# One count per group on TensorE in the edge stage of a graph network layer

**Trace summary.** How to read it: one execution, slowest core, us unless ns; L and a number is a source line. 1 busy time by engine, 2 the same in 40 slices (tenths; PEclk the granted TensorE clock), 3 DMA queues, 4 the chain that set the end, 5 groups by cost and what they waited for, 6 DMA issues and landing times.

```text
span 495.1 us, 7321 instructions
## 1 busy us (share of the span) xinstructions
PE 465.1 (94%) x1946; PEld 344.3 (70%) x1947; DVE 390.5 (79%) x558; ACT 309.9 (63%) x585; POOL 276.7 (56%) x296
## 2 busy tenths in 40 slices
PE   1299999999999999999989999999999999999994
PEld 0035666666666666666668888888888898888884
DVE  7956999998889989899875777779989756752565
ACT  5745788897979989899926555566665673023000
POOL 5677787778777777778204455245653551520242
PEclk9999999999999999999999999999999999999998
DMA  7967988777788777876357332434531140220122
GB/s 262 349 195 236 342 269 294 230 232 217 232 248 274 240 241 232 244 243 180 102 184 265 101 104 92 170 95 140 153 101 65 42 128 1 85 86 0 44 85 85
DMA packets 31698, 85.25 MB, mean 172 GB/s; under 512 B 4880, under 2 KB 5216, under 8 KB 31648
## 3 DMA queue, kind: packets, MB, share of 16 engines
q0 software_dynamic: 12688, 41.17, 27.4%
q1 hardware_dynamic: 18960, 43.52, 26.6%
HBM read 72.08 MB, written 5.25 MB: 156 GB/s over the span
## 4 chain that ended last, share of the span: by engine, by line
PE 41%; DVE 20%; POOL 13%; issue 10%; DMA 6%; ACT 6%; ACTq 1%; DVEq 0%; POOLq 0%; SPq 0%
POOL rows L601 10%; PE ps_u L1345 9%; PE ps_u L1347 8%; PE ps_u L1346 8%; DVE msg_lo L1126 8%; DVE z L1120 7%; PE ps_t L1345 3%; PE ps_t L1347 3%; PE ps_t L1346 3%; DMA rows<-gather_table,src_idx 3%; PE ps_t L1483 2%; ACT msg_hi L802 2%; DMA w_raw<-in_W 2%; PE ps_u L1358 2%; ACT apart L725 1%
## 5 line engine op out<-in xcount | busy, mean ns | idle before, releaser
L601 POOL DMA_INDIRECT rows<-gather_table,src_idx x153 | 163.9, 1071 | 46.6 <-issue 44.5
L802 ACT ACTIVATE msg_hi<-z 128x1024 fp32r<-128x1024 f32 (+1 forms) x79 | 82.8, 1049 | 25.4 <-DVE z L1120 24.0
L619 POOL TENSOR_TENSOR var_eps<-mv,eps_t 128x1 f32<-128x1 f32 x40 | 21.5, 537 | 133.5 <-ACT squares L874 76.1
L1126 DVE SCALAR_TENSOR_TENSOR msg_lo<-z,msg_hi 128x1024 fp32r<-128x1024 f32 (+1 forms) x79 | 95.3, 1209 | 0.0
L1120 DVE TENSOR_TENSOR z<-ps_u,rows 128x1024 f32<-128x1024 f32 (+1 forms) x53 | 64.3, 1213 | 16.7 <-DMA rows<-gather_table,src_idx 5.3
L1380 PE MATMUL ps_t<-msg_lo,onehot 128*128 128x512 f32 x157 | 69.1, 440 | 1.0 <-DVE msg_lo L1126 0.9
L1362 PE MATMUL ps_u<-we_raw,attr_raw 128*128 128x512 f32 x130 | 66.2, 609 | 0.0
L1345 PE MATMUL ps_u<-w_hi,lhs_lo 128*128 128x512 f32 x160 | 64.5, 403 | 1.1 <-DVE lhs_lo L1189 1.1
L1347 PE MATMUL ps_u<-w_hi,lhs_hi 128*128 128x512 f32 x160 | 62.6, 391 | 0.0
L1346 PE MATMUL ps_u<-w_lo,lhs_hi 128*128 128x512 f32 x160 | 62.3, 389 | 0.0
L1380 PE MATMUL ps_t<-msg_hi,onehot 128*128 128x512 f32 x157 | 61.8, 394 | 0.0
(11 more groups left out here) (176 smaller groups left out, 1026.7 us busy)
## 6 DMA issues: line engine op xcount, KB each, us to landing
attr_raw<-in_attr_t SPq DMA_DIRECT2D x20, 512.0 KB, 4.8
w_raw<-in_W SPq DMA_DIRECT2D x24, 256.0 KB, 3.0
tile_in<-mid SPq DMA_DIRECT2D x10, 512.0 KB, 3.5
res<-in_x SPq DMA_DIRECT2D x20, 256.0 KB, 2.6
xin<-in_x SPq DMA_DIRECT2D x5, 512.0 KB, 5.7
out<-work SPq DMA_DIRECT2D x10, 256.0 KB, 2.0
rows<-gather_table,src_idx POOLq DMA_INDIRECT x153, 4.1
gather_table<-tab SPq DMA_DIRECT2D x4, 512.0 KB, 4.7
```

Of the source, the lines that this page charges most:

```text
L601: g.indirect_dma_start(rows[:, group.r, e % TPG, :], None, gather_table[:, :], bass.IndirectOffsetOnAxis(src_idx[:, e:e + 1].bitcast(u32), ...
L802: a.activation(pair(msg_hi, g, p), summed(g, p), ACT.Relu).then_inc(msg_hi_done, 1)
L1126: v.scalar_tensor_tensor(pair(msg_lo, g, p), summed(g, p), 0.0, pair(msg_hi, g, p).bitcast(f32), ALU.max, ALU.subtract).then_inc(msg_lo_do ...
```

**Old kernel.**

| what | before |
|---|---|
| time, median of 3 runs | 497.73 us (497.25 to 498.84) |
| the profiled execution's own time | 496.98 us |
| its span | 495.1 us |
| TensorE (PE) busy | 465.1 us, 94% |
| VectorE (DVE) busy | 390.5 us, 79% |
| ScalarE (ACT) busy | 309.9 us, 63% |
| GpSimd (POOL) busy | 276.7 us, 56% |
| granted TensorE clock, mean | 0.997 |

**Task.**

```python
h = maximum(layernorm(x), 0)                       # nodes
emb = edge_attr @ W_edge + b_edge                  # edges x 512
msg = relu(h[src] + emb)
aggr = segment_sum(msg, dst, num_segments=1250)
h2 = (1 + eps) * h + aggr
h2 = gelu(layer_norm(h2 @ W1 + b1, g1, be1))
h2 = gelu(layer_norm(h2 @ W2 + b2, g2, be2))
h2 = layer_norm(h + h2, gA, bA)
out = x + layer_norm(h2 + gelu(h2 @ M1) @ M2, gB, bB)
```

**Change tried.** TensorE counts one new semaphore, `made`, once per group, after the first embedding of the group after next. The counts of the embeddings (two per group) and those of the scatters (except the last four groups) go, as does one count of TensorE's own queue per step. All that waited for these counts now waits for a number of `made`: z, msg_hi, the splits of the attributes, the one-hot of a second window, the closing of a window, and the transfers of attributes. In TensorE's step the second scatter of the group before last now comes ahead of the second embedding of the next group.

```diff
-        emb_done = [sem("emb_done0"), sem("emb_done1")]
+        made = sem("made")
...
+        def wait_scattered(eng, n):
+
+            if n + 3 < NG:
+                eng.wait_ge(made, n + 3)
+            else:
+                eng.wait_ge(scattered, n - (NG - 4))
...
             def refill_attr(m, r):
-                sp.wait_ge(emb_done[1], 2 * m - ATTRS + 2)
+                sp.wait_ge(made, 2 * m - ATTRS + 2)
...
                 if g.gr >= 4:
-                    act.wait_ge(emb_done[0], g.gr - 2)
+                    act.wait_ge(made, g.gr - 3)
...
                 if not zero(gr, RING - 1):
-                    act.wait_ge(scattered, gr - RING + 1)
+                    wait_scattered(act, gr - RING + 1)
...
                 if not zero(gr):
-                    act.wait_ge(scattered, gr)
+                    wait_scattered(act, gr)
...
                 if p == 0 and not zero(g.gr, RING - 1):
-                    act.wait_ge(scattered, g.gr - RING + 1)
+                    wait_scattered(act, g.gr - RING + 1)
...
                 if g.gr >= 4:
-                    dve.wait_ge(emb_done[0], g.gr - 2)
+                    dve.wait_ge(made, g.gr - 3)
...
-                dve.wait_ge(emb_done[p], g.gr + 1)
+                dve.wait_ge(made, max(1, g.gr + p))
...
-            dve.wait_ge(scattered, NG)
+            wait_scattered(dve, NG)
...
-                last.then_inc(emb_done[p], 1)
+                return last
...
-                if p == g.pairs - 1:
+                if p == g.pairs - 1 and g.gr >= NG - 4:
                     last.then_inc(scattered, 1)
...
                     pe.wait_ge(prefilled, field(word, 6, 6))
                     alone(pe)
-                alone(pe)
...
+                if bank_before is not None:
+                    scatter_last(g.next(-2), 1, bank_before)
                 if n.gr < NG and n.pairs == 2:
                     embed(n, 1)
-                if bank_before is not None:
-                    scatter_last(g.next(-2), 1, bank_before)
                 if g.gr + 2 < NG:
-                    embed(g.next(2), 0)
+                    embed(g.next(2), 0).then_inc(made, 1)
...
             embed(fixed(0), 1)
-            embed(fixed(1), 0)
+            embed(fixed(1), 0).then_inc(made, 1)
```

**Predicted.** The prediction took TensorE and VectorE as both full in the edge stage. To a base of 497.7 us it added 0.9 us, about 0.1 us in each of some nine groups, giving 498.6 us, range 496.4 to 502.5.

**Effect.** Run time went up by 0.56%.

| | before | after |
|---|---|---|
| time, median | 498.53 us (496.28 to 501.96, 32 runs) | 501.64 us (499.14 to 505.33, 32 runs) |
| ratio, 95% interval | | 1.0056, [1.0041, 1.0071] |
| span of the profiled execution | 495.1 us | 499.5 us |
| its own time | 496.98 us | 501.41 us |
| TensorE (PE) busy | 465.1 us | 467.2 us |

The change makes the kernel slower by 0.56%, 2.8 us (the two medians are 3.1 us apart). VectorE, ScalarE and GpSimd are busy as long as before within 0.7 us, and TensorE has as many matmuls as before (1946). So the change adds no work, and apart from that stretch its price is in waits.

What follows compares the result with a forecast made beforehand.

Steps and rivals of the forecast that it cites:

- within 0.3%: Whole kernel: time within 0.3% of the kernel before, chance 0.52, against 0.12 for faster and 0.36 for slower.
- msg_hi would move by about 1.5 us: Mid edge stage: msg_hi moves from 164.23 to about 165.7 us, hidden since VectorE uses it only after z at 167.86.
- 0.5 us of waits of TensorE: Edge stage, 60 to 240 us: TensorE waits only 0.5 us, so most delay passed on while it works costs nothing.
- The smaller play of the second z: z of a group's second pair: play shrinks from some 4.7 to 2.2 us, costing about 0.1 us in some nine groups.
- The counts: TensorE's semaphore counts: next product starts 0.24 us after a counting one, 0.23 us otherwise, so removing them is worth nothing.
- The other side: Earlier scatters free message buffers, removing a quarter of 8.7 us row waits: 495.6 us; 0.12 for over 0.3% faster.

**Why the forecast held in its range and missed the main cause.**

The forecast was 498.6 us from a base of 497.7 us, a loss of 0.9 us or 0.2%. Measured were 501.64 us against 498.53 us, a ratio of 1.0056 or 2.8 us, three times the loss. The time lies in the forecast range (up to 502.5 us) and the direction held, but of three outcomes the likeliest, within 0.3%, did not come. That the direction held was in part luck: the cost that was priced is not the one that was measured, and the two that were found stood in the forecast at nothing.

**The main cause is the start of the edge stage.** `made` is first counted behind the third embed, so both z of group 0 wait for it. The first z began at 40.50 us instead of 31.88, the first gather into a reused row buffer at 42.00 instead of 39.13, and every later gather stood later than before, by 1.3 to 5.1 us, the last by 2.6 us (240.64 against 238.03 us). With this one wait put into the kernel before, it took 500.62 us, ratio 1.0037 [1.0012, 1.0063]; with it alone taken out of the changed kernel, the loss fell from 0.56% to 0.24% [0.04, 0.44]. That the gathers carry this delay to the end is what the traces show by their waits; with only one gather held back by 1.6 us in the kernel before, the ratio was 1.0023 [0.9993, 1.0053], which leaves it open. The forecast looked at one group in the middle of the stage and did not work through the lowest number, although the diff shows it: `max(1, g.gr + p)` gives 1 for both z of group 0. It put the start at nothing without a reason.

**The second part is ScalarE, and it is less firm.** The forecast said that msg_hi would move by about 1.5 us and that this would be hidden, because VectorE needs it later. In the changed kernel it waited for embeds six times between 60 and 240 us, up to 2.13 us. As far as the one trace goes, the forecast was right there for the kernel as measured: the last of these waits was at 183.18 us, and ScalarE then waited for z that waited for rows, so that the late rows set the end. With the start put back, the step fails: ScalarE's last wait for another engine was then 1.29 us for an embed, at its one-hot of a second window, a wait that the forecast did not name, and from there (group 33, where windows change every two or three groups) it has no pause and its chain ends the stage. With only ScalarE's waits moved in the kernel before, the ratio was 1.0024 [1.0000, 1.0048]; with both the start and the counts of the scatters put back in the changed kernel it was 1.0000 [0.9981, 1.0019], against 1.0024 [1.0004, 1.0044] with the start alone. The intervals touch or overlap, so this part is supported and not shown.

**TensorE without idle time says nothing of the ends of the stage.** The forecast took from 0.5 us of waits of TensorE between 60 and 240 us that what leaves TensorE working costs almost nothing. The start lies outside the window that was read; there the products of an embed stood 0.42 to 0.43 us apart, not 0.23, and VectorE waited for them. And in that window GpSimd was as full: before the change its gathers took 140.0 of the 180 us and nearly all of the rest was gaps of about 0.30 us between them, of which it waited 2.1 us for z, never longer than the usual gap. The Trainium skill, page "Perfetto Trace Analysis", section "What 'DMA-bound' means", names one pattern of this kind: the track of the issuing engine is solid with DMA slices, and the time is the making of descriptors, not the moving of data. The trace agrees in that GpSimd's track is full but for these gaps; whether making descriptors or moving data sets the pace, no run here shows. Counted from the first gather, the ninth was 2.62 us later than before, and the last was still 2.36 us later.

**The smaller play of the second z** was to cost 0.1 us in each of nine groups, the whole 0.9 us of the forecast. In the changed kernel z waited for TensorE 0.3 us in all between 60 and 240 us. Put alone into the kernel before, this wait measured 1.0023 [1.0003, 1.0043]; present in the changed kernel with the start and ScalarE's waits put back, it measured nothing, with 5.3 us of waits of z for TensorE. So no part of the loss is shown to be this one, and its own price is not settled.

**The counts were rightly priced at nothing.** The product behind a counting product starts 0.24 us after it, others 0.23 us, before and after the change; with 38 counts put back the ratio to the kernel before was 1.0000 [0.9981, 1.0019]. The Trainium skill, page "TensorE: Matmul & The Clock Gate", section "The cost: per-tile semaphore tail", gives 26.3 ns for each increment in a packed group of tiles; for the 76 counts on products that the change takes off net (79 of embeds and 36 of scatters off, 39 on) that would be an estimate of 2.0 us. No such time shows in the starts here, where a counting product costs about 10 ns more than another. The 38 counts put back would be 1.0 us by it, 0.2%, which the interval only just leaves out.

**The other side** (fewer waits for rows, 495.6 us) did not come: z waited 9.1 us for rows between 60 and 240 us, before 8.7.

**What to carry to other kernels.**

When several counts are folded into one that comes later, write down for the first and the last iteration which work each waiter now waits for: the steady state can have slack where the first use of a ring has none. A delay there can be kept to the end if an engine on that ring works without pauses; find it by the gaps between its instructions, and not by its share of the whole span. For each moved wait ask every engine behind it whether it ever rests before the stage ends, and in the last groups too. When two causes end in the same wait, mending one may only bring the other into force, so test them together as well as alone.

**What the runs showed that was not expected.**

The debt is not seen in z for long. With only z of group 0 late in the kernel before, VectorE was 0.8 us late from group 2 to group 11, and the rest came out as waits for rows from group 11 on (12.6 us of them against 10.3 before, over the stage).

The changes priced alone come to more than the change as a whole: the late first z 0.37%, ScalarE's waits 0.24% and the late second z 0.23% in the kernel before, all together 0.56%. With these intervals that can be chance; it also fits waits of which only the last one counts.

Three of the eight profiled executions have a stretch of 3.4 us, at the end of the edge stage or just behind it, with a granted clock of 0.50 and products of 512 columns 0.43 us apart: that of the kernel after, that with one gather late and that with ScalarE's waits late. TensorE had waited 1.62, 1.49 and 0.93 us just ahead of the products at which it showed; in four others it had waited 1.49 to 1.62 us and the products stood 0.23 us apart. So such a wait does not settle it. Over all executions the mean granted clock was 0.996 with the change and 0.997 and 0.996 in two sets of executions of the kernel before, so nothing here says that the dip is part of the change's price.
